# Two feed-forward layers on one axis of inner units: tiles of 128, expert weights multiplied into the hidden activations, one sum in PSUM

## The chip, the core and the metric

The kernel runs on one core of a Trainium2 chip: TensorE (PE), VectorE (DVE), ScalarE (ACT), GpSimd (POOL) and SyncE (SP), of which SP issues nearly all DMAs. The metric is the device time of one execution in microseconds. Everything is fp32 unless said otherwise.

## What is computed

Four layers, each with an attention part and a feed-forward part, on x of 4 x 256 tokens with 256 channels. Only the feed-forward parts of layers 0 and 3 change:

```python
# layer 0: 8 experts of 176 inner units, top 2 of them, and one shared expert of 704
probs = softmax(x @ gate_w.T)
top_w, top_i = top_k(probs, 2);  top_w = top_w / top_w.sum(-1)
combine = sum over k of top_w * one_hot(top_i)
g, u = x @ w_gate[e], x @ w_up[e]
expert_out = (silu(g) * u) @ w_down[e]
moe_out = sum over e of expert_out[e] * combine[e]
shared_out = (silu(x @ sw_gate) * (x @ sw_up)) @ sw_down
out = moe_out + shared_out * sigmoid(x @ shared_gate_w)

# layer 3: one expert of 704, weights as int32 with zero point 128 and a scale per row
W = (wq - 128) * scale[:, None]
out = (silu(x @ Wg.T) * (x @ Wu.T)) @ Wd.T

# each layer: xn = layernorm(x);  x = x + attention(xn) + feed_forward(xn)
```

All experts are computed for all tokens; an expert that was not chosen has the weight 0.

## The kernel before

The kernel is a row of stages. A stage (class `Stage`) owns its buffers and semaphores, and one block in which each engine runs a program of its own; the engines meet at its end. Nothing of a stage overlaps with the next. Within a stage the order is the order of the code, and an engine waits only where `wait_ge` stands. `x` holds the residual, `xn` the normed rows (tokens on partitions), `xnT` the same with channels on partitions, as two tiles (`KD` = 2) of 128 channels by 1024 tokens.

Layer 0 runs norm `n0`, a second norm `n0a`, the projections, the attention `a0`, the output projection `o0`, then `gate_stage` and `swiglu_stage` "f0". Layer 3 ends with `swiglu_stage` "f3", after which x is stored.

`gate_stage` makes the router's logits on PE (L332), takes the exponentials on ACT and finds the two largest on DVE (`top2_begin`, `top2_end`, L301 writes the weights). The weights go to `combine`, with tokens on partitions: 8 columns for the routed experts, and the sigmoid of the shared gate 4 times.

`swiglu_stage` takes 12 experts of 176 inner units (the shared one is cut into 4) in layer 0, and 4 in layer 3. An expert is two tiles (`f`) of 88 units; the tokens come in two halves (`h`) of 512. Its parts:

- SP loads the weights of the next expert of the pair into `w_in[u]` and `d_in[u]` (L397, L399) when the expert two before is done.
- PE, `up(e, u, h, f)`, L411: gate and up projection of 88 units for 512 tokens, 4 matmuls into `gu`. `down(e, u, h)`, L429: 8 matmuls (4 token tiles of 128, 2 tiles of units) into `y`.
- ACT, L461: tanh of half the gate projection into `sig`.
- DVE, `unit`: L477, sig = (sig + 1) * gate, at once followed by L478, hid = 0.5 * up * sig. `add`, L498: x = x + weight * y, per token tile, with the expert's weight as a scalar for each partition.
- In layer 3 DVE also turns the integers into floats (`widen`, L486 to L490).

A matmul in fp32 gives two records in the trace (MATMUL, PE, and LDWEIGHTS, PEld). The loops run over pairs of experts, in hardware (`Fori`), and the last pair is written out.

Of the kernel before, what the change touches and what calls it, by code (L numbers as in the profile page):

```python
# [270 lines left out]
FI = 88  # L271
NF = 2
# [35 lines left out]
def gate_stage(nc, C, gate_w, combine):  # L308

    with Stage(nc, "gate") as st:
        w = st.sb("w", [P, KD, NE + 1])
        m, m2 = st.sb("m", [P, NT]), st.sb("m2", [P, NT])
        p, keep, weight = (st.sb(n, [P, NT, NE]) for n in ("p", "keep", "weight"))
        sg = st.sb("sg", [P, NT])
        logits = st.ps("logits", [P, NT, NE + 1])
        loaded, logits_ready, shifted_ready, p_ready, chain = (
            st.sem(n) for n in ("loaded", "logits_ready", "shifted_ready", "p_ready", "chain"))  # L320
# [36 lines left out]
def swiglu_stage(nc, name, C, wgu, wd, experts, combine, quant=None):  # L357

    WT = I32 if quant else F32
    with Stage(nc, name) as st:
        w_in = [st.sb(f"w_in{u}", [P, KD, 2, NF * FI], WT) for u in range(2)]
        d_in = [st.sb(f"d_in{u}", [FI, NF, D], WT) for u in range(2)]
        if quant:
            w = [st.sb(f"w{u}", [P, KD, 2, NF * FI]) for u in range(2)]
            d = [st.sb(f"d{u}", [FI, NF, D]) for u in range(2)]
            fscale = st.sb("fscale", [FI, experts, NF, 2])  # L370
# [2650 lines left out]
```

## Time and profile before

| | us |
|---|---|
| median of three runs | 3263.72 (3257.75 to 3268.73) |
| the profiled execution | 3293.43, its span 3291.7 |
| layer 0, `gate_stage`, from SP's first issue | 189.96 to 203.7 |
| layer 0, `swiglu_stage`, from SP's first issue to the last add | 203.70 to 465.45 |
| layer 3, `swiglu_stage`, from SP's first issue to the last add | 3185.95 to 3286.59 |

The share of busy time on the page is an average over all stages. For this change the two stretches above matter, and in them the starts of the instructions in order of time. A row of the timeline merges like instructions that follow each other: its length runs from the first start to the last end, and the number in brackets is the time that the engine stood idle before it, with what ended it.

### The profile page before, as it was taken

The numbers are of one execution on the slowest core, as the hardware profiler recorded it, in microseconds if no ns is written. First come the engines' busy times: TensorE is split into PE (matmuls) and PEld (weight loads), VectorE is DVE, ScalarE is ACT, GpSimd is POOL, SyncE is SP. The second block draws the span as 40 slices with busy tenths as digits, with TensorE's granted clock in tenths as the row PEclk, the third lists the DMA queues.
The fourth block names the chain that finished last, engine by engine and source line by source line (L and its number), as shares of the span: only waits on it lengthen the run. The fifth ranks groups of instructions, "written<-read, shape, count | busy, mean of one in ns | idle before, by whom it ended". The sixth has DMA issues, their size and how long they took to land. (4 is left out here: it accounts for less than half of the span.)

```text
span 3291.7 us, 70623 instructions
## 1 busy us (share of the span) xinstructions
PE 2794.5 (85%) x30366; PEld 1942.6 (59%) x30366; DVE 1828.2 (56%) x2710; ACT 992.8 (30%) x2048; POOL 1030.4 (31%) x782
## 2 busy tenths in 40 slices
PE   4889973999999999999999999871667859968988
PEld 2545531677777777777777778420535537755564
DVE  2524434666666666665666664399548253336633
ACT  2301112443444444444434443100011500015621
POOL 1200001454454445444544453055211400004720
PEclk9979986999999999999999999985778957779999
DMA  2100001000000000000000000000021002220000
GB/s 84 20 20 26 26 11 37 21 24 5 28 28 28 28 27 25 25 8 28 28 28 28 24 21 9 29 0 0 26 73 25 5 30 87 86 75 1 1 15 26
DMA packets 41012, 91.85 MB, mean 28 GB/s; under 512 B 9338, under 2 KB 20828, under 8 KB 38108
## 3 DMA queue, kind: packets, MB, share of 16 engines
q1 hardware_dynamic: 40380, 86.55, 8.7%
q8 instruction: 224, 3.67, 0.5%
q10 hardware_dynamic: 352, 1.18, 0.2%
q14 instruction: 56, 0.45, 0.0%
HBM read 79.97 MB, written 7.73 MB: 27 GB/s over the span
## 5 line engine op out<-in xcount | busy, mean ns | idle before, releaser
L2181 PE MATMUL delta_side<-xnT,delta_w 128*128 128x512 f32 x512 | 255.1, 623 | 9.5 <-DMA delta_cw<-in_l_conv 7.5
L2640 DVE SCALAR_TENSOR_TENSOR delta_conv<-delta_pad,delta_cw,delta_conv 128x1024 f32<-128x1024 f32 x144 | 245.7, 1706 | 0.8
L2100 POOL TENSOR_TENSOR delta_decn<-delta_dec,delta_sbeta 128x512 f32<-128x512 f32 x32 | 48.2, 1507 | 456.7 <-ACT delta_dec L2514 456.7
L411 PE MATMUL f_gu<-xnT,f_w_in 128*88 128x512 f32 x384 | 170.8, 598 | 10.2 <-DMA f_d_in<-in_l_wd 10.2
L2117 POOL TENSOR_TENSOR delta_kqg<-delta_kkq,delta_eg 128x512 f32<-128x512 f32 x96 | 177.7, 1877 | 0.0
L2457 ACT ACTIVATE delta_pad<-delta_side 128x512 f32<-128x512 f32 x128 | 76.5, 599 | 245.1 <-PE delta_side L2181 245.1
L1003 POOL TENSOR_SCALAR mla_probs<-mla_probs,mla_rden 128x256 f32<-128x256 f32 x128 | 119.8, 953 | 89.3 <-DVE mla_rden L1274 89.3
L1446 PE MATMUL slotx_y<-slotx_w,xnT 128*128 128x256 f32 x256 | 58.3, 392 | 100.7 <-DMA slotx_w<-in_l_we 100.7
L2181 PEld LDWEIGHTS delta_side<-xnT,delta_w 128*128 128x128 f32 x512 | 88.4, 191 | 91.0 <-issue 83.2
L2694 DVE TENSOR_TENSOR delta_inv<-delta_inv,delta_ring 128x512 f32<-128x512 f32 x160 | 109.4, 684 | 57.3 <-PE delta_ring L2213 57.2
L2139 POOL TENSOR_TENSOR delta_conv<-delta_conv,delta_sig 128x1024 f32<-128x1024 f32 x32 | 75.9, 2372 | 181.3 <-ACT delta_sig L2471 181.2
L2696 DVE COPY delta_XT<-delta_ring 128x512 f32<-128x512 f32 x64 | 44.3, 692 | 143.9 <-PE delta_ring L2213 143.9
L477 DVE SCALAR_TENSOR_TENSOR f_sig<-f_sig,f_gu 88x512 f32<-88x512 f32 x64 | 43.7, 683 | 144.6 <-ACT f_sig L461 144.6
L411 PEld LDWEIGHTS f_gu<-xnT,f_w_in 128*88 128x88 f32 x384 | 60.7, 158 | 105.2 <-issue 93.0
L2204 PE MATMUL delta_side<-xnT,delta_wz 128*128 128x512 f32 x256 | 120.7, 605 | 0.0
L793 ACT ACTIVATE a_probs<-a_by_key 128x1536 f32<-128x1536 f32 x48 | 69.7, 1452 | 165.7 <-PE a_by_key L744 165.7
L2081 POOL MEMSET delta_pad<- 128x12 f32 x2 | 0.2, 112 | 377.4 <-POOLq L64 377.4
L2370 PE MATMUL delta_side<-delta_wo,delta_y 128*128 128x256 f32 x512 | 117.2, 382 | 0.4 <-issue 0.4
L1446 PEld LDWEIGHTS slotx_y<-slotx_w,xnT 128*128 128x128 f32 x256 | 50.5, 198 | 108.9 <-issue 101.6
L2213 PE MATMUL delta_ring<-delta_PT,delta_PP 64*64 64x64 f32 x3072 | 107.1, 219 | 0.0
L702 POOL TENSOR_SCALAR_AFFINE_SELECT a_probs<-a_probs 128x512 f32<-128x512 f32 x96 | 58.8, 637 | 153.8 <-ACT a_probs L793 153.8
L2213 PE MATMUL delta_ring<-delta_inv,delta_PT 64*64 64x64 f32 x3072 | 106.3, 218 | 0.3 <-DVE delta_inv L2694 0.3
(432 smaller groups left out, 6826.9 us busy)
## 6 DMA issues: line engine op xcount, KB each, us to landing
delta_eg<-decay_rows SPq DMA_DIRECT2D x16, 1024.0 KB, 4.8
mix_w<-in_l_w SPq DMA_DIRECT2D x16, 768.0 KB, 4.8
delta_w<-in_l_win SPq DMA_DIRECT2D x16, 512.0 KB, 3.8
mix_w<-in_l_w SPq DMA_DIRECT2D x16, 384.0 KB, 5.3
f_w_in<-in_l_wgu SPq DMA_DIRECT2D x16, 352.0 KB
delta_wz<-in_l_win SPq DMA_DIRECT2D x16, 256.0 KB, 5.2
delta_wo<-in_l_wout SPq DMA_DIRECT2D x16, 256.0 KB, 2.6
f_d_in<-in_l_wd SPq DMA_DIRECT2D x16, 176.0 KB
```

Source lines behind the costliest of these rows:

```text
L411: ins = pe.matmul(gu[:, f, g, :], w[u][:, k, g, f * FI:(f + 1) * FI], C.xnT[:, k, h * 512:(h + 1) * 512], start=(k == 0), stop=(k == KD - 1))
L1003: ins = pool.tensor_scalar(probs[u % 4][:, t, :], probs[u % 4][:, t, :], rden[u % 4][:, t:t + 1], None, ALU.mult)
L1446: ins = pe.matmul(y[half][:, t, :], C.xnT[:, k, (4 * half + t) * P:(4 * half + t + 1) * P], w[u][:, k, :], start=(k == 0), stop=(k == KD - 1))
L2117: ins = pool.tensor_tensor(kqg[:, c - 1, :, h:h + 3:2, :], kkq[:, :, c, 1:3, :], eg[:, :, c, None, head_rows(h)].broadcast_to([P, B, 2, CK ...
L2139: pool_conved.inc(pool.tensor_tensor(a, a, term, ALU.add))
L2181: ins = pe.matmul(side[:, h, :], w[:, k, f, :], C.xnT[:, k, half(h)], start=(k == 0), stop=(k == KD - 1))
L2204: ins = pe.matmul(side[:, a, :], wz[:, k, h, :], C.xnT[:, k, half(a)], start=(k == 0), stop=(k == KD - 1))
L2213: ins = pe.matmul(ring[hs, bank, (s * B + b) * CK:(s * B + b + 1) * CK], lhs[hs, s, b, :], ident[hs, :] if rhs is None else rhs[hs, s, b, ...
L2370: ins = pe.matmul(side[:, q % 2, t * D:(t + 1) * D], y[:, h, tile * P:(tile + 1) * P], wo[:, h, :], start=(h == 0), stop=(h == 1))
L2457: copied.inc(act.activation(pad[f % 2][:, 2 * h:2 * h + 2, 3:], side[:, h, :].rearrange("p (b s) -> p b s", b=2), ACT.Copy))
L2640: ins = dve.scalar_tensor_tensor(out=a, in0=p[:, :, tap:tap + SEQ], scalar=cw[:, f, tap:tap + 1], in1=a, op0=ALU.mult, op1=ALU.add)
L2694: ins = dve.tensor_tensor(X, X, by_chunk(ring[:, bank, :]), ALU.add)
```

## The change

Both layers put all their inner units on one axis and cut it in tiles of 128: 2112 units (8 x 176 + 704) are 17 tiles in layer 0, 704 are 6 in layer 3, the last tile of each 64 high. A step is a tile and a half of the tokens, so there are 34 and 12. The gate now runs before the attention: it appends the sigmoid as a ninth column, turns the weights (transposes on PE, a copy on ACT) and stores them as rows of tokens in DRAM. In "f0" POOL loads those rows, broadcast over the partitions of the units that they belong to, in 19 DMAs, and multiplies `sig` by them between DVE's two operations. The scaling being done there, `y` sums over all tiles in PSUM, and DVE adds it to x once, at the end. All weights of the layer have room in SBUF; SP issues their loads at once, in five (three) chunks. The loops are written out. The layouts on the host change with it.

```diff
-def gate_stage(nc, C, gate_w, combine):
+def gate_stage(nc, C, gate_w, rows, combine_d, stored):
...
             sp.dma_start(w[:, :, :], gate_w).then_inc(loaded, 16)
+            sp.wait_ge(copied, 1)
+            sp.dma_start(combine_d, rows[:, :]).then_inc(stored, 16)
...
+            pe.wait_ge(weighted, 2)
+            for t in range(NT):
+                ins = pe.transpose(turn[:, t * P:(t + 1) * P], weight[:, t, :], C.ident)
+            ins.then_inc(turned, 1)
...
+            act.wait_ge(turned, 1)
+            act.activation(rows[:, :], turn[:, :], ACT.Copy).then_inc(copied, 1)
...
-            top2_end(C, dve, ch, p[:, :, :], keep[:, :, :], m[:, :], m2[:, :], weight[:, :, :])
-            dve.tensor_copy(combine[:, 0:NE, :], weight[:, :, :].rearrange("p t e -> p e t"))
             ch.link(dve.tensor_scalar(sg[:, :], sg[:, :], 1.0, None, ALU.add))
-            ch.link(dve.reciprocal(sg[:, :], sg[:, :]))
-            for e in range(NE, NE + 4):
-                dve.tensor_copy(combine[:, e, :], sg[:, :])
+            dve.reciprocal(weight[:, :, NE], sg[:, :]).then_inc(weighted, 1)
+            top2_end(C, dve, ch, p[:, :, :], keep[:, :, :], m[:, :], m2[:, :], weight[:, :, 0:NE], weighted)
...
+def swiglu_stage(nc, name, C, wgu, wd, hidden, gated=None, quant=None):
+    tiles = -(-hidden // P)
+    S = 2 * tiles
+    routed = NE * EI // P if gated else 0
...
+        sig = [st.sb(f"sig{u}", [P, 512]) for u in range(2)]
+        hid = [st.sb(f"hid{u}", [P, 512]) for u in range(4)]
+        gu = [st.ps(f"gu{u}", [P, 2, 512]) for u in range(2)]
+        y = st.ps("y", [P, NT, D])
...
+        firsts = [j for j in (0, 1, 3, 6, 11) if j < tiles]
+        chunks = list(zip(firsts, firsts[1:] + [tiles]))
...
         def _(sp):
+            for c, (first, end) in enumerate(chunks):
+                sp.dma_start(w_in[:, first:end, :, :, :], wgu[:, first:end]).then_inc(w_ready[c], 16)
+                sp.dma_start(d_in[:, first:end, :], wd[:, first:end]).then_inc(w_ready[c], 16)
...
+            def up(s):
+                if s < S:
+                    j, h, n = s // 2, s % 2, height(s // 2)
...
+                    if s >= 2:
+                        pe.wait_ge(hid_ready, s - 1)
+                    for g in range(2):
+                        for k in range(KD):
+                            ins = pe.matmul(gu[s % 2][0:n, g, :], w[:, j, k, g, 0:n], C.xnT[:, k, h * 512:(h + 1) * 512],
+                                            start=(k == 0), stop=(k == KD - 1))
+                    ins.then_inc(gu_ready, 1)
+
+            def down(s):
+                if s >= 0:
+                    j, h, n = s // 2, s % 2, height(s // 2)
+                    pe.wait_ge(hid_ready, s + 1)
+                    for t in range(4):
+                        ins = pe.matmul(y[:, 4 * h + t, :], hid[s % 4][0:n, t * P:(t + 1) * P], d[0:n, j, :],
+                                        start=(j == 0 and t % 2 == 0), stop=(j == tiles - 1), skip_group_check=True)
+                        if j == tiles - 1 and t % 2:
+                            ins.then_inc(y_ready, 1)
+
+            for s in range(S + 2):
+                up(s)
+                down(s - 2)
...
+        @block.gpsimd
+        def _(pool):
+            if gated:
+                combine_d, stored = gated
+                pool.wait_ge(stored, 16)
+                for j in range(routed):
+                    for e, r, n in segments(j):
+                        pool.dma_start(weight[j][r:r + n, :], combine_d[e:e + 1, :].broadcast_to([n, T])).then_inc(weight_in[j], 16)
+                pool.dma_start(weight[routed][:, :], combine_d[NE:NE + 1, :].broadcast_to([P, T])).then_inc(weight_in[routed], 16)
+                for s in range(S):
+                    i, n = min(s // 2, routed), height(s // 2)
+                    pool.wait_ge(half_ready, s + 1)
+                    pool.wait_ge(weight_in[i], 16 * (len(segments(i)) if i < routed else 1))
+                    pool.tensor_tensor(sig[s % 2][0:n, :], sig[s % 2][0:n, :], weight[i][0:n, s % 2 * 512:(s % 2 + 1) * 512],
+                                       ALU.mult).then_inc(weighted, 1)
...
+            def first(s):
+                if s < S:
+                    n = height(s // 2)
+                    dve.wait_ge(tanh_ready, s + 1)
+                    dve.scalar_tensor_tensor(out=sig[s % 2][0:n, :], in0=sig[s % 2][0:n, :], scalar=1.0, in1=gu[s % 2][0:n, 0, :],
+                                             op0=ALU.add, op1=ALU.mult).then_inc(half_ready, 1)
+
+            def second(s):
+                if s >= 0:
+                    j, n = s // 2, height(s // 2)
+                    if gated:
+                        dve.wait_ge(weighted, s + 1)
+                    else:
+                        dve.wait_ge(half_ready, s + 1)
+                    dve.scalar_tensor_tensor(out=hid[s % 4][0:n, :], in0=gu[s % 2][0:n, 1, :],
+                                             scalar=hscale[0:n, j, 1:2] if quant else 0.5, in1=sig[s % 2][0:n, :],
+                                             op0=ALU.mult, op1=ALU.mult).then_inc(hid_ready, 1)
...
             if quant:
...
+                widen(0)
+                for s in range(S):
+                    if s % 2 == 0:
+                        widen(s // 2 + 1)
+                    first(s)
+                    second(s)
+            else:
+                for s in range(S + 1):
+                    first(s)
+                    second(s - 1)
+            for i in range(NT // 2):
+                dve.wait_ge(y_ready, i + 1)
+                xs = C.x[:, 2 * i:2 * i + 2, :]
+                dve.tensor_tensor(xs, xs, y[:, 2 * i:2 * i + 2, :], ALU.add)
```

In layer 3 ACT issues the DMAs of the scales, and `widen(j)` waits for tile j's chunk and converts that tile.

What stands on PE at the start of layer 0's feed-forward part before (w_in0 is the first expert's weights, and the rows without a tile set registers or branch):

```order
L411 MATMUL f0_gu<-xnT,f0_w_in0 88x512 x4
L408 REGISTER_ALU
L411 MATMUL f0_gu<-xnT,f0_w_in0 88x512 x4
L424 REGISTER_ALU
L426 ISA
L429 MATMUL f0_y<-f0_d_in0,f0_hid 128x256 x8
L411 MATMUL f0_gu<-xnT,f0_w_in0 88x512 x4
```

And now, with the two buffers gu0 and gu1 and the four hid0 to hid3:

```order
L427 MATMUL f0_gu0<-xnT,f0_w 128x512 x4
L427 MATMUL f0_gu1<-xnT,f0_w 128x512 x4
L427 MATMUL f0_gu0<-xnT,f0_w 128x512 x4
L436 MATMUL f0_y<-f0_d,f0_hid0 128x256 x4
L427 MATMUL f0_gu1<-xnT,f0_w 128x512 x4
L436 MATMUL f0_y<-f0_d,f0_hid1 128x256 x4
```

Down matmuls came in groups of eight after every two up groups, and come in groups of four after every one.

On DVE, in the same place, before:

```order
L477 SCALAR_TENSOR_TENSOR f0_sig<-f0_sig,f0_gu 88x512
L40 REGISTER_ALU
L478 SCALAR_TENSOR_TENSOR f0_hid<-f0_gu,f0_sig 88x512
L495 ISA
L498 ISA
L498 SCALAR_TENSOR_TENSOR x<-f0_y,l0f_combine,x 128x256
```

And now:

```order
L486 SCALAR_TENSOR_TENSOR f0_sig0<-f0_sig0,f0_gu0 128x512
L486 SCALAR_TENSOR_TENSOR f0_sig1<-f0_sig1,f0_gu1 128x512
L496 SCALAR_TENSOR_TENSOR f0_hid0<-f0_gu0,f0_sig0 128x512
L486 SCALAR_TENSOR_TENSOR f0_sig0<-f0_sig0,f0_gu0 128x512
L496 SCALAR_TENSOR_TENSOR f0_hid1<-f0_gu1,f0_sig1 128x512
L486 SCALAR_TENSOR_TENSOR f0_sig1<-f0_sig1,f0_gu1 128x512
```

The second operation of a step moved behind the first operation of the next step, and the adds into x are gone from between.

On POOL, which had no work there, from the start of the stage (15 more DMAs stand where rows are left out):

```order
L464 DMA f0_weight0<-combine_rows_d 128x1024
L464 DMA f0_weight1<-combine_rows_d 48x1024
L464 DMA f0_weight1<-combine_rows_d 80x1024
...
L465 DMA f0_weight11<-combine_rows_d 128x1024
L470 TENSOR_TENSOR f0_sig0<-f0_sig0,f0_weight0 128x512
L470 TENSOR_TENSOR f0_sig1<-f0_sig1,f0_weight0 128x512
```

All 19 DMAs came to stand ahead of the first multiply.

## Rows read from the trace of the kernel before

**Rows 1.** The page, busy us of each engine, share of the span, instructions
```profile
PE 2794.5 (85%) x30366; PEld 1942.6 (59%) x30366; DVE 1828.2 (56%) x2710; ACT 992.8 (30%) x2048; POOL 1030.4 (31%) x782
```

**Rows 2.** Stretches: us, then PE, PEld, DVE, ACT, POOL busy, clock, DMA
```profile
208.90:457.60 248.70, 246.56 (x752) 130.63 (x752) 103.89 (x188) 28.46 (x48) 0.00 (x0) 0.99 0.07 22
```

**Rows 3.** Groups by line, layer 0: records, busy us, mean ns, idle before
```profile
L411 PE MATMUL f_gu<-xnT,f_w_in 128*88 128x512 f32 x384 | 170.8, 598 | 10.2 <-DMA f_d_in<-in_l_wd 10.2
...
L429 PE MATMUL f_y<-f_d_in,f_hid 88*128 88x256 f32 x384 | 89.4, 387 | 2.1 <-DVE f_hid L478 2.1
```

**Rows 4.** Instructions in order (start us, us), layer 1's recurrence
```profile
706.17 3.60 PE L2204 MATMUL delta_side<-xnT,delta_wz 128*128 128x512 f32 x8
```

**Rows 5.** Instructions in order, feed-forward layer 0: start, steady part, end
```profile
203.70 0.35 SPq L397 DMA_DIRECT2D f_w_in<-in_l_wgu  x1
...
208.94 12.53 PE L411 MATMUL f_gu<-xnT,f_w_in 128*88 128x512 f32 x24 [10.22 <-DMA f_d_in<-in_l_wd]
...
218.07 0.59 ACT L461 ACTIVATE f_sig<-f_gu 88x512 f32<-88x512 f32 x1 [2.84 <-PE f_gu L411]
...
221.31 3.62 PE L429 MATMUL f_y<-f_d_in,f_hid 88*128 88x256 f32 x16
...
221.51 0.59 ACT L461 ACTIVATE f_sig<-f_gu 88x512 f32<-88x512 f32 x1 [2.84 <-PE f_gu L411]
...
222.13 0.68 DVE L477 SCALAR_TENSOR_TENSOR f_sig<-f_sig,f_gu 88x512 f32<-88x512 f32 x1 [2.03 <-ACT f_sig L461]
...
222.85 0.69 DVE L478 SCALAR_TENSOR_TENSOR f_hid<-f_gu,f_sig 88x512 f32<-88x512 f32 x1
...
457.62 6.13 PE L429 MATMUL f_y<-f_d_in,f_hid 88*128 88x256 f32 x16 [2.12 <-DVE f_hid L478]
...
463.79 1.66 DVE L498 SCALAR_TENSOR_TENSOR x<-f_y,l0f_combine,x 128x256 f32<-128x256 f32 x4 [6.22 <-PE f_y L429]
```

**Rows 6.** Tiles: one operation's ns (min/median/max), first and last start
```profile
L498 DVE SCALAR_TENSOR_TENSOR x<-f_y,l0f_combine,x x96: 473/476/487, 225.1 to 465.0; 128x256 f32<-128x256 f32 x96
...
L2147 POOL TENSOR_TENSOR delta_core<-delta_core,delta_rs x64: 1037/1042/1046, 735.2 to 2088.8; 128x512 f32<-128x512 f32 x64
...
L2054 SPq DMA_DIRECT2D delta_eg<-decay_rows x16: 326/327/432, 534.2 to 1962.3; - x16
```

**Rows 7.** Instructions in order, feed-forward layer 3
```profile
3185.95 0.32 SPq L391 DMA_DIRECT2D f_fscale<-in_l_fscale  x1
...
3187.02 0.37 SPq L397 DMA_DIRECT2D f_w_in<-in_l_wgu  x1
...
3193.11 12.07 PE L411 MATMUL f_gu<-xnT,f_w 128*88 128x512 f32 x24 [7.90 <-DVE f_d L490]
...
3201.78 0.68 ACT L461 ACTIVATE f_sig<-f_gu,f_hscale 88x512 f32<-88x512 f32 x1 [2.75 <-PE f_gu L411]
...
3227.00 3.72 PE L429 MATMUL f_y<-f_d,f_hid 88*128 88x256 f32 x16 [1.17 <-DVE f_hid L478]
...
3285.17 1.42 DVE L498 SCALAR_TENSOR_TENSOR x<-f_y,x 128x256 f32<-128x256 f32 x4 [7.19 <-PE f_y L429]
```

**Rows 8.** The page's DMA issues: KB of each, median us to landing
```profile
delta_eg<-decay_rows SPq DMA_DIRECT2D x16, 1024.0 KB, 4.8
```

**Rows 9.** Instructions in order: a pair of transposes, the gate, ACT's copies
```profile
182.54 0.69 PE L879 MATMUL o_tp<-ident,l_o 128*128 128x128 f32 x2
...
201.87 0.22 DVE L301 TENSOR_TENSOR gate_weight<-gate_keep,gate_m 128x64 f32<-128x64 f32 x1
...
475.32 1.08 ACT L233 ACTIVATE xnT<-n_tp 128x512 f32<-128x512 f32 x2 [3.32 <-PE n_tp L218]
```

**Rows 10.** Stretches, output projection and latent attention, columns as in rows 2
```profile
165.00:190.00 25.00, 24.23 (x55) 13.63 (x54) 3.37 (x8) 3.75 (x12) 0.00 (x0) 0.50 0.00 0
...
3050.00:3100.00 50.00, 47.09 (x258) 29.53 (x258) 32.13 (x65) 31.43 (x103) 34.74 (x38) 1.00 0.00 1
```

**Rows 11.** Instructions in order, a pause in latent attention
```profile
3059.96 1.10 PE L1062 MATMUL mla_bank<-mla_keys,mla_q 128*128 128x256 f32 x4 [1.46 <-ACT mla_probs L1171]
```

More of the change, by code:

```diff
@@ L379, in swiglu_stage @@
-        names = ("scales", "wide", "gu_ready", "tanh_ready", "hid_ready", "y_ready", "x_added", "chain")
-        scales, wide, gu_ready, tanh_ready, hid_ready, y_ready, x_added, chain = map(st.sem, names)
-        w_ready = [st.sem(f"w_ready{u}") for u in range(2)]
-        block = st.block()
-        pairs = experts // 2
+            w_in = st.sb("w_in", [P, tiles, KD, 2, P], I32)
+            d_in = st.sb("d_in", [P, tiles, D], I32)
+            fscale = st.sb("fscale", [P, tiles, 2])
+            hscale = st.sb("hscale", [P, tiles, 2])
@@ new lines, in swiglu_stage @@
+            dscale = st.sb("dscale", [P, D])
+        else:
+            w_in, d_in = w, d
+        weight = [st.sb(f"weight{j}", [P, T]) for j in range(routed + 1)] if gated else []
+        sig = [st.sb(f"sig{u}", [P, 512]) for u in range(2)]
+        hid = [st.sb(f"hid{u}", [P, 512]) for u in range(4)]
+        gu = [st.ps(f"gu{u}", [P, 2, 512]) for u in range(2)]
+        y = st.ps("y", [P, NT, D])
+        scales, scaled, wide, gu_ready, tanh_ready, half_ready, weighted, hid_ready, y_ready = (
+            st.sem(n) for n in ("scales", "scaled", "wide", "gu_ready", "tanh_ready", "half_ready", "weighted", "hid_ready", "y_ready"))
@@ new lines, in swiglu_stage, with height, chunk, segments @@
+        firsts = [j for j in (0, 1, 3, 6, 11) if j < tiles]
+        chunks = list(zip(firsts, firsts[1:] + [tiles]))
+        w_ready = [st.sem(f"w_ready{c}") for c in range(len(chunks))]
+        weight_in = [st.sem(f"weight_in{j}") for j in range(len(weight))]
+        block = st.block()
+        def height(j):
+            return min(P, hidden - j * P)
+        def chunk(j):
+            return max(c for c, (first, _) in enumerate(chunks) if first <= j)
+        def segments(j):
+            out, r = [], 0
+            while r < P:
+                e = (j * P + r) // EI
+                n = min(P, (e + 1) * EI - j * P) - r
+                out.append((e, r, n))
+                r += n
+            return out
@@ L433, in turn @@
-            def turn(i, last):
-                for u in range(2):
-                    e = 2 * i + u
-                    up(e, u, 0, 1)
-                    up(e, u, 1, 0)
-                    down(e, u, 0)
-                    up(e, u, 1, 1)
-                    if u == 0:
-                        first_up(i, 1)
-                    elif not last:
-                        first_up(i + 1, 0)
-                    down(e, u, 1)
-            first_up(0, 0)
-            with pe.Fori(0, pairs - 1) as i:
-                turn(i, False)
@@ L452, in _ @@
+            for s in range(S + 2):
+                up(s)
+                down(s - 2)
         @block.scalar
         def _(act):
[L454 to L462 removed]
+            if quant:
+                act.dma_start(fscale[:, :, :], quant[0]).then_inc(scales, 16)
+                act.dma_start(dscale[:, :], quant[1][None, :].broadcast_to([P, D])).then_inc(scales, 16)
+                act.wait_ge(scaled, 2)
```

173 lines of the change are left out of this document (46 added, 127 removed).

## The prediction

> **What bounds the kernel now.** I read the busy line of the profile's page first: TensorE (PE) is busy 85% of the span, so PE time matters, if a stage's own waits allow it [rows 1]. Then the stretch of the first feed-forward layer alone: PE busy 246.6 of 248.7 us, granted clock 0.99 of 2.4 GHz, VectorE (DVE) 42%, ScalarE (ACT) 11%, GpSimd (POOL) nothing [rows 2]. That layer is bound by the number of PE instructions. The groups by line say how many: 384 records of the up projection and 384 of the down projection, two per fp32 matmul [rows 3]. The second such layer, at the end, has a third of that.
>
> **PE's price per matmul.** Eight up records of 512 columns with a full 128-wide stationary tile take 3.60 us; less the last one's overhang that is (3.60 - 0.60) / 7 = 0.43 us per record, 3.44 for eight [rows 3, 4]. The 88-wide tiles of now run at the same pace: ACT's starts, one per eight records, stand 221.51 - 218.07 = 3.44 us apart [rows 5]. So a full tile costs what an 88-row tile costs. Down: (3.62 - 0.39) / 15 = 0.215 per record, 1.72 for eight, and contraction over 88 or 128 rows is again one pass [rows 3, 5].
>
> **What goes.** Layer 0: 2112 inner units are 24 tiles of 88 now, 17 of 128 then (the last half full, at full price). Call (tile, half of the tokens) a step: 34 steps of 8 up and 8 down records, 34 x 5.16 = 175.4 us of PE against 384 x 0.43 + 384 x 0.215 = 247.7. Layer 3: 12 steps, 61.9 us against 82.6. The 96 and 32 scaled adds into x on DVE go too; PE never waited for them, so that is worth nothing.
>
> **What the new order adds in layer 0.** Before, DVE did both its operations of a unit together. Now it stands as first(s), second(s-1), and PE may start up(s+1) only when second(s-1) has freed the PSUM pair. first(s) needs tanh(s), which needs up(s). So after each up(s) PE has only down(s-2), 1.72 us, while this chain runs: 0.20 from PE's next start to ACT, 0.62 to DVE, 0.60 to the second DVE operation, 0.69 for it [rows 5]. The 0.60 is 0.68 less 0.08, the overlap of DVE instructions that do not wait for each other: four adds take 1.66 us and one takes 0.476, so they start 0.395 apart [rows 5, 6]. Pick-up is 0.05 (PE's last down ends at 463.75, DVE starts at 463.79) [rows 5], and PE's restart costs 0.10 (16 records in 3.72 instead of 3.62 after a wait) [rows 5, 7]. Chain: 2.26 us, so PE loses 0.54 per step: a step takes 3.44 + 2.26 = 5.70, not 5.16.
>
> POOL's multiply comes between first and second. Its like is 1.04 us for 128x512 from plain tiles [rows 6]. It starts right after first(s-1), a whole step before second(s-1) is due, so it has some 5 us; even twice its length costs nothing, except once at the end. ACT's tanh and DVE's two operations add up to less than half a step.
>
> **The start of layer 0.** SP issues at T, PE started 208.94 - 203.70 = 5.24 later and needed 217.87 - 208.94 = 8.93 for the first two groups, 2.05 more than at full clock [rows 5]. I keep both. Up(2) could then start at T + 5.24 + 8.93 + 2.26 = 16.4. But it needs the first multiply, and POOL issues 19 DMAs (6.3 MB of broadcasts) ahead of it. No DMA issued from POOL is in this trace. Lower bound: SP's issue of a broadcast, 0.33 us, gives 6.2 us [rows 6], hidden. Upper bound: each as slow as its transfer, 4.8 us per MB, gives 29 us [rows 8]. Neither row is near a POOL issue, so I take the middle, 17.5. Then weighted at 18.6, up(2) at 19.4, 3.0 late; and PE, idle for 5 us, falls back to 1.2 GHz, as it did after a wait of 2.12 us near the end of the stage (16 down records in 6.13 us) [rows 5], 2.05 more. Start: 16.4 + 5.0 = 21.4, bounds 16.4 and 33.
>
> For a DMA issued from GpSimd the Trainium skill ("DMA: Bandwidth & Descriptors", section "Latency and other measured facts") gives about 1 us to the first byte, the time of writing the descriptors in software. By that figure the 19 would take an estimated 19 us and the forecast would be 1.5 us longer. No run here shows it yet.
>
> Weights: 6.7 MB from SP and 6.3 MB from POOL share the DMA engines. At 1 MB per 4.8 us [rows 8] and half each, tile 1 is in at about 11 us and tile 6 by 43; they are wanted at 21 and 78. No wait.
>
> **The end of layer 0.** After up(33): down(32) may start 2.26 later and takes 1.72; second(33) has to wait for POOL, ready at 0.20 + 0.62 + 0.68 + 1.09 + 0.69 = 3.3, which down(32) hides. Down(33) ends at 5.70, the last add (now 128x512, 0.69) at 6.45.
>
> **Layer 0 in sum.** 21.4 + 31 x 5.70 + 3.44 + 6.45 = 208.0 us, against 463.79 + 1.66 - 203.70 = 261.75 now [rows 5]: **-53.7**.
>
> **The gate.** It moves ahead of the attention and is paid there in the same way. It gains two DVE steps ahead (0.4), eight transposes (a pair takes 0.69, say 2.4 in all), an ACT copy of 1024 columns (1.08), pick-ups and SP's issue (0.6), and loses what stood between its last weight (202.09) and SP's issue at 203.70 beyond the barrier, 1.0 [rows 5, 9]: **+3.5**. The store's landing is hidden by the attention.
>
> **Layer 3.** Here DVE does first(s) and second(s) together, so PE has a whole step of slack and widening (about 0.9 per tile) fits. Start: PE came 6.09 after the first weight issue; the scales' two issues, 1.07 ahead of it, go to ACT's queue: 6.0 (5 to 7). Then 8.47 for two cold groups, 10 x 5.16, 3.44 and 0.8 for the last add: 70.3, against 3285.17 + 1.42 - 3185.95 = 100.6 [rows 7]: **-30.3**. That is more than the 20.7 of PE because the start gets shorter, and the waits (1.17 us and the like) and the slow last group, for which DVE waits 7.19 us, go as well [rows 7].
>
> **Sum.** -53.7 + 3.5 - 30.3 = -80.5 us. The profiled execution took 3293.4 us, 30 more than the median of the three timed runs; it would take 3213. The sum taken from the median: 3263.7 - 80.5 = **3183 us**, 2.5% faster.
>
> **Rivals.**
> A, the forecast: each step of layer 0 loses about 0.5 us on the DVE order. Chance 0.55.
> B, the order costs nothing, because semaphores and restart are cheaper than I read: 31 x 0.54 = 16.7 us better, 3166. For it: only the pauses count, and I have three examples. Against: the chain is 2.1 us by plain rows before any restart. 0.13.
> C, POOL's issues are at their upper bound: 11 us worse, 3194. 0.15.
> D, the clock. Layer 0 now has a PE pause in every step where it had none. If the granted clock goes to 1.2 GHz because of them, a step takes 2 x 5.16 = 10.3 us, 4.6 more than 5.70. All 31 steps: +143, 3326, **slower than before**; it decides from 18 steps of 31 on. For it: the output projection is 97% busy in short groups and ran at 0.50 throughout [rows 10]. Against: latent attention, with pauses up to 1.46 us and 94% busy, held 1.00 [rows 10, 11], and layer 3 kept its pace through a pause of 1.17 (16 records in 3.72) [rows 7]. My pauses are 0.54. In full 0.05; in part (5 to 10 steps, 3206 to 3229) 0.09.
> On D the Trainium skill ("TensorE: Matmul & The Clock Gate", section "A second HAM failure mode: psum-queue depth-cycling") tells of a kernel whose PE idled briefly between matmul groups while cycling PSUM buffers, and whose clock swung between both levels. By that rule the time would be D's; of the two stages in the rows, one agrees and the other, nearer in load, does not.
> E, the change does not shorten PE's work, since a fuller stationary tile makes each record longer. Then 3264 or more. The 3.60 us for eight 128-wide records speaks plainly against it [rows 4]. 0.03.
>
> **Numbers.** Range 3162 to 3214: B with 4 us for layer 3's start below, C and a few steps of D above; outside is about 0.17. Faster by over 0.3% (10 us, about what a measurement can tell from no change): A, B, C and D in part, 0.92. Within 0.3%: 0.03. Slower: 0.05.
>
> **What would show it.** Up records: 272 and 96; down the same. In layer 0 PE waits some 32 times for DVE's second operation, about 0.5 us each; a step is 5.7 us; PEclk stays 1.0. A first wait for DVE (through POOL) of about 5 us shows POOL's issues. Layer 3 has no wait after its start, and steps of 5.16. If the steps are 5.16 in layer 0, my chain is wrong; if they are 10, the clock is.

## Result, and the profile after

| | median | runs |
|---|---|---|
| before | 3266.2 us | 3257.8 to 3279.7 (4) |
| changed | 3171.4 us | 3169.5 to 3218.8 (4) |
| changed, in more rounds later | 3182.8 us | 3174.7 to 3195.6 (6), before beside it 3261.3 (3252.6 to 3281.5, 11) |

The ratio is 0.9703 (0.9660 to 0.9746), and 0.9758 (0.9725 to 0.9790) in the longer comparison: 95 and 78 us faster, where 80.5 was forecast. The run of 3218.8 us lies over 1.5% above the fastest of the changed kernel and is left out of the first ratio. The profiled execution of the changed kernel took 3170.2 us, against 3293.4 before: 123 us less. So the first question was why three comparisons of the same two kernels say 78, 95 and 123.

The busy line of the changed kernel's page and its group of up records (beside [rows 1, 3]), and then the windows of both feed-forward stretches (beside [rows 2], same columns), each from the stage's first weight issue to its last add:

```profile
PE 2663.8 (84%) x30086; PEld 1868.5 (59%) x30086; DVE 1752.5 (55%) x2543; ACT 982.9 (31%) x2031; POOL 1083.3 (34%) x835
...
L427 PE MATMUL f_gu<-xnT,f_w 128*128 128x512 f32 (+1 forms) x368 | 173.5, 617 | 24.9 <-DVE f_hid L496 13.5
```

```profile
209.49:414.72 205.23, 187.99 (x544) 101.03 (x544) 46.49 (x72) 20.29 (x34) 53.25 (x53) 0.97 0.22 64
3090.73:3163.43 72.70, 64.95 (x192) 35.87 (x192) 24.51 (x42) 8.24 (x12) 0.00 (x0) 0.95 0.11 35
```

The up records are 368 instead of 512 (272 and 96, as forecast). Layer 0's stage takes 205.2 us (before 261.75) and layer 3's 72.7 (before 100.64). TensorE's waits for another engine over layer 0's stretch (total us, times, longest):

```profile
PE f_gu L427 <- DVE f_hid L496: 13.5, 32, 2.1
```

Thirty-two waits for DVE's second operation. The kernel before had one such wait in this layer, 2.1 us at its end [rows 3]. Here one is 2.1 us as well, the others 0.37 each. One such step, from the timeline (start, duration, engine, line, operation, idle time ahead of it and who ended it):

```profile
341.23 3.67 PE L427 MATMUL f_gu<-xnT,f_w 128*128 128x512 f32 x8 [0.38 <-DVE f_hid L496]
344.94 0.60 ACT L454 ACTIVATE f_sig<-f_gu 128x512 f32<-128x512 f32 x1 [5.18 <-PE f_gu L427]
345.57 0.69 DVE L486 SCALAR_TENSOR_TENSOR f_sig<-f_sig,f_gu 128x512 f32<-128x512 f32 x1 [4.49 <-ACT f_sig L454]
346.18 0.68 DVE L496 SCALAR_TENSOR_TENSOR f_hid<-f_gu,f_sig 128x512 f32<-128x512 f32 x1
347.00 3.67 PE L427 MATMUL f_gu<-xnT,f_w 128*128 128x512 f32 x8 [0.37 <-DVE f_hid L496]
```

This is the loop of the forecast: up, tanh, first(s), second(s-1), next up. It closes in 347.00 - 341.23 = 5.77 us (forecast 5.70). Over the 170 us from 230 on, all such steps, the granted clock, the last column but two, stays at 1.00:

```profile
230.00:400.00 170.00, 158.78 (x473) 86.94 (x472) 38.62 (x60) 17.40 (x30) 37.97 (x30) 1.00 0.15 44
```

The start of layer 0, which answers to the first lines of [rows 5]:

```profile
209.98 9.69 POOL L464 DMA_DIRECT2D f_weight<-combine_rows_d  x18 [37.35 <-POOLq L64]
...
212.44 9.54 PE L427 MATMUL f_gu<-xnT,f_w 128*128 128x512 f32 x16 [3.68 <-DMA f_d<-in_l_wd]
...
220.21 1.28 POOL L470 TENSOR_TENSOR f_sig<-f_sig,f_weight 128x512 f32<-128x512 f32 x1
...
222.65 0.69 DVE L486 SCALAR_TENSOR_TENSOR f_sig<-f_sig,f_gu 128x512 f32<-128x512 f32 x1 [2.75 <-ACT f_sig L454]
223.25 0.68 DVE L496 SCALAR_TENSOR_TENSOR f_hid<-f_gu,f_sig 128x512 f32<-128x512 f32 x1
...
224.08 5.37 PE L427 MATMUL f_gu<-xnT,f_w 128*128 128x512 f32 x8 [2.10 <-DVE f_hid L496]
```

GpSimd's 19 issues were over at 220.2, 10.2 us after their start. Its first multiply ended at 221.49, yet second(0) started only at 223.25, right behind first(1). So what TensorE waited for at up(2) was DVE's order again, and GpSimd had no part in it. The eight records then took 5.37 us instead of 3.67. The granted clock was 1.00 (2.4 GHz) from 222 to 224 us, while TensorE stood idle for 2.10 us, and 0.53 (1.2 GHz for nearly all of it) from 224.0 to 226.5.

Layer 3, beside [rows 7]:

```profile
3091.16 0.44 ACTq L449 DMA_DIRECT2D f_dscale<-in_l_dscale  x1
...
3096.53 0.17 DVE L502 TENSOR_SCALAR f_hscale<-f_fscale 128x6 f32<-128x6 f32 x1 [6.09 <-DMA f_dscale<-in_l_dscale]
...
3097.75 12.45 PE L427 MATMUL f_gu<-xnT,f_w 128*128 128x512 f32 x24 [7.76 <-DVE f_d L479]
3110.04 1.89 PE L436 MATMUL f_y<-f_d,f_hid 128*128 128x256 f32 x8
...
3115.20 1.89 PE L436 MATMUL f_y<-f_d,f_hid 128*128 128x256 f32 x8
...
3147.98 3.65 PE L427 MATMUL f_gu<-xnT,f_w 128*64 128x512 f32 x8
...
3153.48 3.65 PE L427 MATMUL f_gu<-xnT,f_w 128*64 128x512 f32 x8
```

TensorE waits for no other engine after the first group's start, and the steps are 3115.20 - 3110.04 = 5.16 us. The start is later than forecast, because DVE waits for the broadcast of the down scales, which landed 5.3 us after its issue on ACT's queue.

The gate, which ran from SP's issue at 189.96 to the next stage's at 203.70 (13.7 us), now stands ahead of the attention:

```profile
29.14 0.35 SPq L324 DMA_DIRECT2D gate_w<-in_l_gate  x1
...
41.69 1.88 PE L338 MATMUL gate_turn<-ident,gate_weight 128*9 128x128 f32 x8 [3.70 <-DVE gate_weight L300]
43.60 1.01 ACT L348 ACTIVATE combine_rows<-gate_turn 9x1024 f32<-9x1024 f32 x1 [4.74 <-PE gate_turn L338]
...
45.42 0.36 SPq L189 DMA_DIRECT2D n0a_gs<-in_l_gain  x1
```

45.42 - 29.14 = 16.3 us, so +2.5 (forecast +3.5).

**In sum** the parts that the change touches gained 56.5 - 2.5 + 27.9 = 81.9 us in the traces. The other 41 us between the two profiled executions lie almost wholly in code that is the same in both: the mixture stage of layer 2. Its windows, of before and then of the changed kernel:

```profile
2740.00:2800.00 60.00, 55.89 (x550) 46.94 (x551) 19.30 (x56) 5.46 (x9) 0.00 (x0) 0.75 0.26 84
```

```profile
2740.00:2800.00 60.00, 55.42 (x754) 49.88 (x753) 27.03 (x75) 7.78 (x12) 0.00 (x0) 1.00 0.35 110
```

Granted clock 0.75 against 1.00 on the same instructions. 1.00 is 2.4 GHz and 0.50 is 1.2; 0.75 is a mean, for the clock went to and fro between the two: in the execution of before it was 1.00 from 2712 to 2718 us and 0.50 from 2719 to 2725. One of its groups in the tile view, before and changed (min/median/max ns, first and last start):

```profile
L1692 PE MATMUL mix_out<-mix_y,mix_placeT x384: 269/421/421, 2730.2 to 2926.3; 128*128 128x256 bf16 x192
```

```profile
L1685 PE MATMUL mix_out<-mix_y,mix_placeT x384: 270/273/421, 2677.3 to 2832.9; 128*128 128x256 bf16 x192
```

From the stage's first to its last matmul by tile mix_out the changed kernel took 179.3 us, and the one before 220.5. With that 41.2 taken out, the two executions differ by 82.0 us. That this meets the 81.9 is partly chance: the unedited stages ahead of "f0" took 3.3 us longer in the changed kernel's execution, and those between "f0" and "f3", the mixture left out, 3.2 less. Whether the change has a hand in the stage's clock was one of the two questions for the runs; the other was whether the 0.37 us pauses are DVE's order.

### The profile page after: what moved, and what is told of

Same layout as the page of the kernel before. It is cut to its first block and busy times, and to the rows that moved or that the text cites. A ratio compares the mean times of both kernels' runs of the same rounds, so it can differ in the third digit from the quotient of the medians.

```text
span 3168.5 us, 69502 instructions
## 1 busy us (share of the span) xinstructions
PE 2663.8 (84%) x30086; PEld 1868.5 (59%) x30086; DVE 1752.5 (55%) x2543; ACT 982.9 (31%) x2031; POOL 1083.3 (34%) x835
## 5 line engine op out<-in xcount | busy, mean ns | idle before, releaser
L427 PE MATMUL f_gu<-xnT,f_w 128*128 128x512 f32 (+1 forms) x368 | 173.5, 617 | 24.9 <-DVE f_hid L496 13.5
L1439 PE MATMUL slotx_y<-slotx_w,xnT 128*128 128x256 f32 x256 | 58.3, 392 | 100.6 <-DMA slotx_w<-in_l_we 100.6
L486 DVE SCALAR_TENSOR_TENSOR f_sig<-f_sig,f_gu 128x512 f32<-128x512 f32 (+1 forms) x46 | 31.6, 686 | 197.7 <-ACT f_sig L454 197.7
L427 PEld LDWEIGHTS f_gu<-xnT,f_w 128*128 128x128 f32 (+1 forms) x368 | 67.6, 192 | 111.8 <-issue 98.9
L2206 PEld LDWEIGHTS delta_ring<-delta_PT,delta_PP 64*64 64x64 f32 x3072 | 97.4, 135 | 14.2 <-issue 10.6
```

What stands on the lines that cost most here:

```text
L427: ins = pe.matmul(gu[s % 2][0:n, g, :], w[:, j, k, g, 0:n], C.xnT[:, k, h * 512:(h + 1) * 512], start=(k == 0), stop=(k == KD - 1))
L1439: ins = pe.matmul(y[half][:, t, :], C.xnT[:, k, (4 * half + t) * P:(4 * half + t + 1) * P], w[u][:, k, :], start=(k == 0), stop=(k == KD - 1))
L2206: ins = pe.matmul(ring[hs, bank, (s * B + b) * CK:(s * B + b + 1) * CK], lhs[hs, s, b, :], ident[hs, :] if rhs is None else rhs[hs, s, b, ...
```

## Experiments

Names: up(s), down(s), first(s) and second(s) as in the prediction. The line numbers in an experiment's rows are those of its own kernel, a few above the changed kernel's where its edit adds lines (L429 for L427, L501 for L496).

**1. DVE's order undone in the new scheme** (order):

```
-                for s in range(S + 1):
-                    first(s)
-                    second(s - 1)
+                for s in range(S):
+                    first(s)
+                    second(s)
```

> DVE takes first(s) and then second(s) of the same step, instead of first(s), second(s-1). Theory A (the order costs the pause): second(s-1) no longer waits for the tanh of up(s), the pause of 0.37 us before each up goes, a step of layer 0 takes 5.16 us instead of 5.77, 31 x 0.61 = 19 us, and the start gets 2 to 4 us shorter (up(2) then waits only for GpSimd's first multiply). Layer 0's feed-forward goes from 205 to 182 to 184 us, the whole to about 3150. Rival B (the pause has another cause, such as the restart of TensorE or the write of the hidden units that down(s-2) reads): steps stay at 5.7 and the time at 3171. Rival G (GpSimd's multiply of 1.27 us, now between the two operations on DVE, becomes the late one): steps of 5.3 to 5.7.

Measured: 3160.3 us median (3153.6 to 3175.1), ratio 0.9684 (0.9634 to 0.9734). TensorE in layer 0's first 20 us:

```profile
212.15 13.53 PE L427 MATMUL f_gu<-xnT,f_w 128*128 128x512 f32 x24 [5.43 <-DMA f_d<-in_l_wd]
225.51 1.89 PE L436 MATMUL f_y<-f_d,f_hid 128*128 128x256 f32 x8
...
230.68 1.67 PE L436 MATMUL f_y<-f_d,f_hid 128*128 128x256 f32 x7
```

Three up groups in a row without a pause, and steps of 230.68 - 225.51 = 5.17. In steady state DVE waits for GpSimd inside the step, and TensorE does not notice:

```profile
345.02 0.69 DVE L486 SCALAR_TENSOR_TENSOR f_sig<-f_sig,f_gu 128x512 f32<-128x512 f32 x1 [2.40 <-ACT f_sig L454]
345.79 1.26 POOL L470 TENSOR_TENSOR f_sig<-f_sig,f_weight 128x512 f32<-128x512 f32 x1 [3.90 <-DVE f_sig L486]
345.92 3.60 PE L427 MATMUL f_gu<-xnT,f_w 128*128 128x512 f32 x8
347.09 0.69 DVE L496 SCALAR_TENSOR_TENSOR f_hid<-f_gu,f_sig 128x512 f32<-128x512 f32 x1 [1.37 <-POOL f_sig L470]
```

From TensorE's first matmul to the last add layer 0 takes 180.3 us, against 202.3: 22.0 less, as theory A said (from SP's first issue 185.0 against 205.2, where 182 to 184 was expected). Rivals B and G fall. The timed median fell by 11 us only, and in this execution the mixture stage took 195.2 us. That is the second question again.

**2. Layer 0 alone** (layer0): layer 3 calls the feed-forward of the kernel before, with its tiles of 88 and its own weights' layout.

```
-        swiglu_stage(nc, "f3", C, A["l3_wgu"], A["l3_wd"], SI, None, (A["l3_fscale"], A["l3_dscale"]))
+        swiglu_stage_old(nc, "f3", C, A["l3_wgu"], A["l3_wd"], 4, None, (A["l3_fscale"], A["l3_dscale"]))
```

> Only layer 0 is changed, layer 3 keeps the old feed-forward. By the trace layer 3's part of the change is worth 28 us: 3171 + 28 = 3199, and layer 3's stretch from the first weight issue to the last add is back at 100.6 us. Rival: the parts depend on each other (the clock, the DMA queues), then it is not additive and differs from 3199 by more than 8 us. On the 45 us that the two traces differ by between layer 2's projection and layer 3, in code that the change leaves alone: if the mixture stage falls into its slow clock (granted 0.74) by the chance of the run, some of the runs here lie about 45 us above the others; if it depends on what runs before it, all runs here are like the changed kernel's, since everything ahead of the mixture stage is the same.

Measured: 3199.3 us (3189.2 to 3210.0), ratio 0.9807 (0.9757 to 0.9857). As expected, but the spread is wide; experiment 6 repeats it in a narrower one. Layer 3's stretch took 98.5 us, where 100.6 was expected: the old code varies there by 2 to 3 us between executions (98.0 to 100.6 in four). All that stands ahead of the mixture stage is as in the changed kernel. That stage took 178.6 us here.

**3. The new scheme with tiles of 88** (tile88):

```
-    tiles = -(-hidden // P)
+    F = 88
+    tiles = -(-hidden // F)
```

and F for P in the tiles, the weights' layout and the segments.

> The new scheme with tiles of 88 units, as before the change: 48 and 16 steps of 8 up and 8 down matmul records instead of 34 and 12. Theory (a record costs the same for 88 and for 128 units, so the gain is the number of instructions): layer 0 takes 205.2 + 14 x 5.77 = 286 us, 24 more than before the change, and layer 3 72.7 + 4 x 5.16 = 93 us, 8 less than before. The whole: 3171 + 81 + 20 = 3272, about the kernel before. Rival E (a record's price grows with the units in the tile): steps of about 4 us, layer 0 near 205 and the whole near 3171.

Measured: 3271.4 us (3263.8 to 3288.9, 10 runs), ratio 1.0010 (0.9974 to 1.0047): all of the gain is gone. Layer 0's stage takes 283.6 us (286 expected) and layer 3's 92.0 (93). A record's pace is that of a full tile:

```profile
343.61 3.64 PE L428 MATMUL f_gu<-xnT,f_w 128*88 128x512 f32 x8 [0.37 <-DVE f_hid L497]
...
349.34 3.21 PE L428 MATMUL f_gu<-xnT,f_w 128*88 128x512 f32 x7 [0.37 <-DVE f_hid L497]
```

Steps of 349.34 - 343.61 = 5.73 us (5.77 with 128), but 48 of them. Rival E falls. The fuller tiles are worth 283.6 - 205.2 = 78.4 us in layer 0 and 92.0 - 72.7 = 19.3 in layer 3. The rest of the new scheme costs 21.8 us in layer 0 (283.6 against 261.8 before) and earns 8.6 in layer 3 (92.0 against 100.6, or 6 to 7 against the 98.0 to 99.0 that the layer of before took in other executions); which of its parts earns that was not tried. In layer 0 the loss is DVE's order, as an estimate: 45 steps of 5.73 instead of 5.16 are 26 us. What the single sum in PSUM, and the weights moved ahead of the down projection, would be worth there with the plain order was not run; they are what allows full tiles across the borders of experts of 176 units.

**4. GpSimd's multiply twice** (pooltwice):

```
+                    pool.wait_ge(spare, s)
+                    pool.tensor_tensor(extra[0:n, :], sig[s % 2][0:n, :], weight[i][0:n, s % 2 * 512:(s % 2 + 1) * 512],
+                                       ALU.mult).then_inc(spare, 1)
                     pool.tensor_tensor(sig[s % 2][0:n, :], sig[s % 2][0:n, :], weight[i][0:n, s % 2 * 512:(s % 2 + 1) * 512],
                                        ALU.mult).then_inc(weighted, 1)
```

> GpSimd multiplies every step of layer 0 twice, the first time into a spare tile. Theory (the multiply has a whole step of slack, since second(s-1) is not due before first(s)): the 34 more multiplies of 1.27 us cost nothing in the steps, at most 1.3 us at the end; 3171 to 3173. Rival: the multiply is on the path, or DVE and GpSimd slow each other down at the shared memory port: up to 34 x 1.27 = 43 us, 3214.

Measured: 3200.0 us (3164.7 to 3213.9). The median alone would speak for the rival; but one of the four runs is 3164.7, below the changed kernel's fastest at 3169.5. The waits of TensorE in layer 0:

```profile
PE f_gu L429 <- DVE f_hid L501: 13.5, 32, 2.1
...
PE f_y L438 <- DVE f_hid L501: 0.7, 1, 0.7
```

The 32 waits are 13.5 us in all, the same as without the second multiply, and 0.7 us is new at the end. From the first matmul to the last add it is 203.3 us instead of 202.3. Nearly all of the rest is the mixture stage, 213.2 us in this execution. So the multiply is off the path, as the prediction had it.

**5. Both kernels without the mixture stage** (nomix_after, nomix_before):

```
-            mixture_stage(nc, C, A["l2_w13"], A["l2_w2"], place, w3, x3)
```

> The changed kernel without the mixture stage of layer 2 (its rows are left as they are, so the output is another). In the six profiles so far that stage took 178.6 to 220.5 us, with the granted clock at 0.74 for none, some or all of it. Theory M (that stage alone makes the medians differ by more than the change's own 82 us, by chance of the run): this kernel takes 3170 - 179 = 2991 us, its runs lie within 10 us of each other, and the kernel before without the stage takes 82 us (79 to 86) more. Rival N (the change earns the rest, some 12 us, in other places): the two kernels without the stage differ by 92 us or more.

> The kernel before the change, also without the mixture stage. Theory M: 2991 + 82 = 3073 us, with a spread below 10 us where the full kernel's runs spread over 48 us. Rival N: 3083 us or more.

Measured: 2987.3 us (2986.1 to 2995.1) and 3064.7 us (3061.1 to 3067.5). The spreads shrink to 9 and 6 us, where the changed kernel's first four runs spread over 49 and those of the kernel before, in five comparisons, over 22 to 49. The difference is 77.4 us. That is a little below theory M's 79 to 86 and far from rival N's 92: the change earns nothing outside the stages that it touches. The traces of these two agree with 77.4. Layer 0's stage took 261.3 and 207.1 us (in the latter TensorE started 4.6 us after SP's first issue, not 2.95); the gate took 2.4 us more; layer 3's stage took 99.0 and 72.7. That makes 54.2 - 2.4 + 26.3 = 78.1 us, a better figure of the change than the 81.9 of the first pair of traces.

**6. The same for the reordered kernel and for layer 0 alone** (nomix_order, nomix_layer0), with the edits of experiments 1 and 2.

> The changed kernel with DVE taking first(s) and second(s) together in layer 0, without the mixture stage. In its own profile the reordering took the stretch from TensorE's first matmul to the last add of layer 0 from 202.3 to 180.3 us, but the timed runs showed 11 us only. Theory M (the mixture stage's clock hides the rest, by chance): 2987.3 - 22 = 2965 us, within 4. Rival H (half of the 22 us is paid back in a later stage): 2976.

> Only layer 0 changed, layer 3 with its old feed-forward, without the mixture stage. By the traces layer 3's part is 98.5 - 72.7 = 25.8 us (or 27.9 by the profile of the kernel before), layer 0's the rest: 2987.3 + 26 to 28 = 3013 to 3015 us, and 3064.7 - 3014 = 51 us for layer 0 with its gate. Rival: the parts are not additive, and the time is off by more than 5 us.

Measured: 2967.5 us (2964.4 to 2970.8), 19.9 less than the changed kernel, and 3014.5 us (3011.0 to 3014.6). Theory M again; rival H falls. By these medians layer 3 is worth 3014.5 - 2987.3 = 27.2 us and layer 0 with its gate 3064.7 - 3014.5 = 50.2. The two add up to 77.4 by arithmetic; the test is the traces of experiment 5, which have 26.3 and 54.2 - 2.4 = 51.8. So the parts don't depend on each other by more than 2 us.

**7. Twice the DMA issues on GpSimd** (issues2):

```
                 for j in range(routed):
                     for e, r, n in segments(j):
+                        pool.dma_start(spare[j][r:r + n, :], combine_d[e:e + 1, :].broadcast_to([n, T])).then_inc(spare_in, 16)
+                for j in range(routed):
+                    for e, r, n in segments(j):
                         pool.dma_start(weight[j][r:r + n, :], combine_d[e:e + 1, :].broadcast_to([n, T])).then_inc(weight_in[j], 16)
```

> GpSimd issues the 18 broadcasts of the routed tiles twice, the first time into spare tiles, so 37 issues stand ahead of its first multiply. Theory (an issue costs 0.53 us, and GpSimd's queue is hidden until up(2) needs its first multiply): the issues end 9.5 us later, 229.8 instead of 220.2, the first multiply ends at 231, up(2) starts at about 231.9 instead of 224.1, so 7.8 us more: 3178 on the same basis, with steps of 5.77 after that. Rival C (issues slow down when more descriptors are queued or the transfers share the queues with the weights of the layer, 12.6 MB instead of 6.3): the multiply starts at 235 or later, or tiles of weights come late and TensorE waits for DMA in the steps; 3185 to 3200.

Measured: 3213.5 us (3209.0 to 3244.1). The theory missed by 31 us, in where the cost arises:

```profile
227.80 0.54 POOL L470 DMA_DIRECT2D f_weight<-combine_rows_d  x1
259.63 2.49 POOL L475 TENSOR_TENSOR f_sig<-f_sig,f_weight 128x512 f32<-128x512 f32 x2 [31.29 <-DMA f_weight<-combine_rows_d]
...
261.76 5.86 PE L429 MATMUL f_gu<-xnT,f_w 128*128 128x512 f32 x8 [41.51 <-DVE f_hid L501]
```

```profile
208.00:228.00 20.00, 8.93 (x16) 3.65 (x16) 1.38 (x2) 1.19 (x2) 19.29 (x37) 0.76 0.94 270
228.00:245.00 17.00, 0.00 (x0) 0.00 (x0) 0.00 (x0) 0.00 (x0) 0.34 (x1) 0.50 1.02 294
245.00:260.00 15.00, 0.00 (x0) 0.00 (x0) 0.00 (x0) 0.00 (x0) 0.37 (x1) 0.50 1.04 254
```

The issues did cost 0.53 us each and ended at 228.3. But the first wanted broadcast, issued at 218.4, landed at 259.5, behind six megabytes of spare broadcasts on its own queue and beside the layer's weights; all 16 DMA engines were busy throughout (a busy share of 0.94 to 1.04). It is the place in the queue that made it late: SP's last weights landed at 249.1, much as in the changed kernel (248.8), where six megabytes of broadcasts in GpSimd's queue were all in at 256.5. TensorE stood for 41.5 us. Rival C was right in kind (the transfers, not the issues) and low in size. After that the steps are 5.77 again. One of the four runs took 3244.1 us; no trace of it was kept, and its cause is open.

**8. A longer pause in every step** (pause):

```
                     first(s)
+                    if s < S:
+                        dve.wait_ge(spared, s)
+                        dve.tensor_tensor(extra[:, :], C.xnT[:, 0, :], C.xnT[:, 1, :], ALU.add).then_inc(spared, 1)
                     second(s - 1)
```

> In layer 0 DVE adds two tiles of 128x1024 into a spare one between first(s) and second(s-1), so that TensorE's pause in each step grows from 0.37 us by about 1.15 to 1.5 us. Theory (pauses of that length, like the 1.46 us of the latent attention, leave the granted clock at 1.0): steps of 6.9 us, 31 x 1.15 = 36 us more, 3206. Rival D (the clock falls to 1.2 GHz under such pauses): a step takes the pause and 10.3 us of TensorE, 11.8 us, 31 x 6.0 = 187 us more, 3357; or it swings and the time is in between.

Measured: 3213.5 us (3210.3 to 3224.2).

```profile
343.98 1.22 DVE L519 TENSOR_TENSOR f_extra<-xnT 128x1024 f32<-128x1024 f32 x1
344.14 2.18 POOL L472 TENSOR_TENSOR f_sig<-f_sig,f_weight 128x512 f32<-128x512 f32 x1 [4.73 <-DVE f_sig L488]
345.12 0.68 DVE L498 SCALAR_TENSOR_TENSOR f_hid<-f_gu,f_sig 128x512 f32<-128x512 f32 x1
345.94 3.67 PE L429 MATMUL f_gu<-xnT,f_w 128*128 128x512 f32 x8 [1.51 <-DVE f_hid L498]
```

```profile
230.00:410.00 180.00, 140.74 (x417) 77.02 (x416) 63.01 (x78) 15.52 (x26) 56.65 (x26) 1.00 0.16 42
```

Pauses of 1.51 us in each step of 6.90, four times those of the change, and the granted clock stays at 1.00 over 180 us. Layer 0's stage takes 244.3 us, 39 more than the changed kernel's (36 expected from 31 steps; all 34 pay). Rival D falls for pauses up to that length.

**9. More rounds** (again: the changed kernel as it is; order_again: experiment 1 as it is).

> The changed kernel as it is, in more rounds. Without the mixture stage its runs spread over 9 us; with it, theory M says that they lie between 2987 + 179 = 3166 us (that stage at full clock throughout) and 2987 + 221 = 3208 us (0.74 throughout), and that the median of 3171.4 seen first was a lucky draw of three in four near the lower end: a median of 3171 to 3190, some runs above 3185. Rival P (the change also moves the mixture stage into its fast state): nearly all runs at 3168 to 3174.

> The faster version (DVE takes first(s), then second(s)) in more rounds, beside the changed kernel. Theory M: the lower end is 2967 + 179 = 3146 us and the median lies within 15 us of the changed kernel's less 20. Rival H (half of the gain is paid back in full kernels): 11 us below it or less, also at the lower end.

Measured: 3182.8 us (3174.7 to 3195.6), and 3157.7 us (3143.9 to 3168.8), ratio 0.9676 (0.9640 to 0.9711). The changed kernel's mixture stage took 185.2 us in this profile, where it had taken 179.3. The 3171 of the first comparison was a draw near the lower end. The reordered kernel is the fastest here: 25 us below the changed one in these medians, 20 without the mixture stage.

**The mixture stage.** In the ten profiles with it, it took 220.5, 179.3, 195.2, 178.6, 182.2, 213.2, 187.8, 181.7, 185.2 and 179.1 us. The changed kernel has had 179.3 and 185.2, the reordered one 195.2 and 179.1, with nothing edited between. Within an execution there are stretches at about 0.75 and stretches at 1.00, in other places each time. In experiment 1 (1.00 from 2716 us on):

```profile
2660.00:2700.00 40.00, 37.19 (x380) 31.59 (x379) 13.52 (x38) 3.89 (x6) 0.00 (x0) 0.76 0.27 89
2700.00:2740.00 40.00, 37.22 (x446) 32.11 (x445) 16.04 (x46) 4.91 (x7) 0.00 (x0) 0.89 0.29 92
```

In the profile of experiment 9 the changed kernel ran it at 1.00 from 2676 us on, fell back (0.73 between 2754 and 2785), and was at 1.00 again from 2785. What sets these points was not tried. Nor do the ten profiles bound it: 2987.3 us and the longest stage seen, 220.5, make 3208, and one run of the changed kernel took 3218.8. That it varies between executions of one kernel is shown; that every kernel here has the same chances is not, from four to ten runs each.

## Why the prediction was right, and where it missed

The time: 3183 us forecast; 3171.4 measured first, 3182.8 in more rounds, both well inside 3162 to 3214. The gain: 80.5 us forecast, 81.9 by the touched stages of the first traces, 78.1 by those of the kernels without the mixture stage, and 77.4 by their medians. That the later median meets the forecast to a microsecond is partly luck, since the terms below miss in both directions.

- **PE's price per record, and the count.** Right: 272 and 96 up records, and tile88 shows that 88 and 128 units cost the same. This is more than the whole gain: 78.4 + 19.3 = 97.7 us, of which the rest of the scheme takes some back.
- **The loss per step to DVE's order** (31 x 5.70). Right in mechanism, shown by experiment 1; in size it was forecast at 31 x 0.54 = 16.7 us, and undoing it gave 20 to 22. The step was 5.77: the up group after a pause reaches ACT in 3.71 us, where 3.64 was taken. The other links were 0.63, 0.61 and 0.82 against 0.62, 0.60 and 0.84. That adds 2 us. The loss of 0.61 us shows as a wait of 0.37 only, since 0.07 of a slower restart (eight records in 3.67 us instead of 3.60) and 0.17 of the last down record, which nothing overlaps before a pause (0.39 instead of 0.215), count as busy.
- **The start of layer 0** (21.4 us). This is the step that failed most. Its cause, GpSimd's issues at 17.5 us, was not there: they took 10.2 us, 0.53 each, and were hidden. The Trainium skill ("DMA: Bandwidth & Descriptors", section "Latency and other measured facts") gives about 1 us to the first byte of such a DMA; the prediction's estimate of 19 us read that as time on the issuing engine, and the trace has 0.53 us on the engine and 7.6 us at the least to landing. Up(2) came 14.6 us after SP's issue, not 21.4. The clock's fall was there as charged, 1.7 us against 2.05, but after an idle of 2.10 us and not of 5. By up(3) the start was 22.1 us, against 21.4 + 5.7 = 27.1: 5.0 better. 3.0 of these are GpSimd's wait that did not come. 2.3 are TensorE's start, 2.95 us after SP's issue and not 5.24, and that was luck: in the profiles of again and nomix_after it was 4.6 us, and the stage took 207.2 and 207.1 us, against 208.0 forecast.
- **The weights' transfers, "no wait".** Right, but with less margin than the text makes believe: the first broadcast landed 7.6 us after its issue, some 2 us before first(0) was done, and issues2 shows that 6 MB more on GpSimd's queue ahead of the first tile costs 39 us.
- **GpSimd's multiply.** 1.27 us, not 1.04; off the path, as said, except 0.7 at the end when doubled.
- **The tail and the gate.** 10.06 us from up(33) to the last add, against 9.89; +2.5 us, against +3.5, because eight transposes took 1.88 and not 2.4 us and the pick-ups were shorter.
- **Layer 3** (70.3). 72.7: the start was 7.0 us, at the upper bound of 5 to 7, since the scales' broadcast on ACT's queue lands later than the first weights; the cold groups took 0.4 more; the last steps, with the half-high tile, took 5.50 instead of 5.16 and the tail 9.95 instead of 9.40. The steps between are 5.16 to the digit. The forecast gave a shorter start as one reason why layer 3 gains more than TensorE's 20.7 us; it was not one, 7.0 us against 7.16 before [rows 7]. By tile88 the fuller tiles are 19.3 us of it and the rest of the scheme 8.6.
- **Rival D.** Given 0.05 in full and 0.09 in part; it did not come. The Trainium skill ("TensorE: Matmul & The Clock Gate", section "A second HAM failure mode: psum-queue depth-cycling") tells of short idles between groups that make the clock swing. Here it stayed at 1.00 with a pause of 0.37 us in each step of 5.77, and with 1.51 in each of 6.90. Only the single idle of 2.10 us, soon after the cold start, was followed by a fall.
- **What the prediction did not see** is that its base moves. I wrote that the profiled execution lay 30 us above the median and took it as an offset. The reason was in its own trace: a granted clock of 0.75 in the mixture stage, with matmuls of 421 ns in the median whose shortest were 269.

## To carry to other kernels

Count TensorE's instructions, not their fill: tiles cut at a natural border (176 = 2 x 88) can cost a third more steps (16 against 12 in layer 3, and 48 against 34 in layer 0) than tiles that run across it, and moving a per-group factor to where the sum can run on pays for a few extra operations elsewhere. When a loop is software-pipelined on one engine, ask which release the late operand now waits behind: first(s) ahead of second(s-1) cost 20 us here, though DVE was busy for less than a quarter of the stage (46.49 of 205.23 us), and the plain order was faster. And before a difference of medians is explained, subtract stage by stage between traces; a stage that no edit touched and that differs by 41 us must be taken out, by leaving it out of both kernels if need be.

## What I had not expected of the hardware

- In the same stage with the same instructions TensorE's clock either stays at 2.4 GHz (granted 1.00) or goes to and fro between 2.4 and 1.2 (0.75 in the mean), for a part of the stage that differs from one execution to the next, 178.6 to 220.5 us in all.
- DVE and GpSimd in experiment 8: a 128x512 multiply on GpSimd took 2.18 us beside DVE's add of two SBUF tiles, and 1.26 to 1.28 us beside DVE's second(s-1), one of whose operands is in PSUM. The Trainium skill ("SBUF — State Buffer", section "Who interferes with whom") says that a DVE instruction with two SBUF inputs contends with a GpSimd instruction that reads SBUF, and one with at most one SBUF input outside certain fast modes does not; both rows agree with it.
- A DMA issue on GpSimd holds the engine for 0.50 to 0.77 us, whether 19 or 37 stand in a row, while its landing goes from 7.6 to 36.9 us.
